# Seven products of half blocks in place of eight in the binary feed-forward of a fused layer

## What was changed

The feed-forward is done for two pairs at a time (a group). The two pairs' convolved rows form a matrix of 2 x 2 blocks (pair by half of the contraction), the signs another of 2 x 2 blocks (half of the contraction by half of the output), and seven products of blocks give the four quarters of the output (Winograd's form of Strassen's scheme). A product is 8 matmuls of 512 columns: 4 blocks of the contraction, high and low part. The four sums of the left blocks (s1 to s4) are made by VectorE for each group, the four of the signs (t1 to t4) by GpSimd once, from signs of half size, so that the scale is doubled. Three banks are kept; p2 is summed on p1, p7 and p4 on p6, p3 on p5, and what has to be read in between is read into p1_sum, rest12, rest21 and rest22. Tensors are placed anew in SBUF. At the start the second x is loaded into another buffer, the output weights are turned after the second part of q and k instead of before it, and the bias row has a semaphore of its own. At the change of stages the order of the engines' work is a new one.

```diff
+PRODUCTS = ("p1", "p6", "p2", "p5", "p7", "p3", "p4")
+OPERANDS = {"p1": ("a11", "b11"), "p6": ("s2", "t2"), "p2": ("a12", "b21"), "p5": ("s1", "t1"),
+            "p7": ("s3", "t3"), "p3": ("s4", "b22"), "p4": ("a22", "t4")}
+USED_BY = {a: p for p, (a, b) in OPERANDS.items()}
+HIGHS = ("a11", "a12", "s2", "s1", "s3", "s4", "a22")
+SUMS = ("s1", "s2", "s3", "s4")
...
-VALS_AT = WQK_AT + 64 * KB
+VALS_AT = WQK_AT + 64 * KB + 32
...
+            def load_x1(u, c):
+                if live(u - 1, QUADS):
+                    if c == 0:
+                        sp.wait_ge(rest_in, 3 * u - 2)
+                        sp.wait_ge(result_ready, 4 * u - 3)
+                    else:
+                        sp.wait_ge(rest_in, 3 * u - 1)
+                        sp.wait_ge(rest22_out, u)
+                sp.wait_ge(x1_stored, 16 * (2 * u + c + 1))
+                sp.dma_start(x1_res[:, c, :, :].rearrange("p q j -> p (q j)"), x1_d[2 * u + c]).then_inc(x1_in[c], 16)
+
+            def store_result(u, c):
+                sp.wait_ge(result_ready, 4 * u + 3 + c)
+                sp.dma_start(out_rows[2 * u + c], result[:, c, :]).then_inc(out_stored[c], 16)
+
+            def group(u):
+                for c in range(2):
+                    if live(u + 2, QUADS):
+                        load_window(2 * u + 4 + c, u + 2, c)
+                    if live(u + 1, QUADS):
+                        load_x1(u + 1, c)
+                    if live(u + 2, QUADS):
+                        load_conv_bias(2 * u + 4 + c, u + 2, c)
+                for c in range(2):
+                    store_result(u, c)
...
                     load_x(0, 0, 0)
+                    load_x(1, 0, 1)
...
+            def mix_signs(n):
+
+                out, one, other, op = (("t3", "b22", "t1", ALU.subtract), ("t2", "t3", "b11", ALU.add),
+                                       ("t1", "t1", "b11", ALU.subtract), ("t4", "b21", "t2", ALU.subtract))[n]
+                if n == 0:
+                    pool.wait_ge(sign_plain, 4)
+                    pool.wait_ge(qkv_acc, 6 * QUADS)
+                else:
+                    pool.wait_ge(sign_mixed, n)
+                nc.gpsimd.tensor_tensor(sign[out][:, :, :], sign[one][:, :, :].bitcast(F32),
+                                        sign[other][:, :, :].bitcast(F32), op).then_inc(sign_mixed, 1)
...
+            def low_block(u, name):
+                pool.wait_ge(blk_high, len(HIGHS) * u + HIGHS.index(name) + 1)
+                source = {"a11": halves(0, 0), "a12": halves(0, 1), "a22": halves(1, 1)}.get(name)
+                if source is None:
+                    source = sums[name][:, :, :]
+                nc.gpsimd.tensor_tensor(blk_lo[name][:, :, :], source, blk_hi[name][:, :, :].bitcast(F32),
+                                        ALU.subtract).then_inc(blk_low[name], 1)
+
+            def rest_of_first(u):
+                pool.wait_ge(p1_out, u + 1)
+                pool.wait_ge(x1_in[0], 16 * (u + 1))
+                pool.wait_ge(x1_in[1], 16 * (u + 1))
+                if live(u - 1, QUADS):
+                    pool.wait_ge(result_ready, 4 * u)
+                for rest, c, half in ((rest12, 0, 1), (rest21, 1, 0)):
+                    nc.gpsimd.tensor_tensor(rest[:, :].rearrange("p (j q) -> p j q", q=PH),
+                                            p1_sum[:, :].rearrange("p (j q) -> p j q", q=PH),
+                                            x1_res[:, c, :, half * (NJ // 2):(half + 1) * (NJ // 2)].rearrange("p q j -> p j q"),
+                                            ALU.add).then_inc(rest_in, 1)
+
+            def rest_of_last(u):
+                pool.wait_ge(rest22_out, u + 1)
+                nc.gpsimd.tensor_tensor(rest22[:, :], rest22[:, :], p1_sum[:, :], ALU.add).then_inc(rest_in, 1)
+
+            def group(u):
+                rest_of_first(u)
+                if live(u + 1, QUADS):
+                    low_block(u + 1, "a11")
+                if live(u + 2, QUADS):
+                    window_low_part(2 * u + 4, u + 2, 0)
+                if live(u + 1, QUADS):
+                    low_block(u + 1, "a12")
+                rest_of_last(u)
+                if live(u + 2, QUADS):
+                    window_low_part(2 * u + 5, u + 2, 1)
+                if live(u + 1, QUADS):
+                    for name in ("s2", "s1", "a22"):
+                        low_block(u + 1, name)
...
+            def first_out(u):
+                act.wait_ge(prod_acc, done(u, "p1"))
+                if live(u - 1, QUADS):
+                    act.wait_ge(rest_in, 3 * u)
+                nc.scalar.activation(p1_sum[:, :], sum_a[:, :], ACT.Copy, scale=scale2[:, 0:1]).then_inc(p1_out, 1)
+
+            def group(u):
+                if isinstance(u, int) and u == 0:
+                    act.wait_ge(scaled, 1)
+                first_out(u)
+                if live(u + 1, QUADS):
+                    high_block(u + 1, "a11")
+                if live(u + 2, QUADS):
+                    window_high_part(2 * u + 4, u + 2, 0)
+                if live(u + 1, QUADS):
+                    high_block(u + 1, "a12")
+                if live(u + 2, QUADS):
+                    window_high_part(2 * u + 5, u + 2, 1)
+                if live(u + 1, QUADS):
+                    for name in HIGHS[2:]:
+                        high_block(u + 1, name)
...
+            def add_sums(u, *names):
+                for name in names:
+                    k = SUMS.index(name)
+                    if live(u - 1, QUADS):
+                        dve.wait_ge(blk_low[name], u)
+                    if isinstance(u, int) and u == 0 and k == 0:
+                        dve.wait_ge(sign_plain, 4)
+                    if k == 0:
+                        dve.wait_ge(conv_added, 4 * u + 4)
+                        one, other, op = halves(1, 0), halves(1, 1), ALU.add
+                    if k == 1:
+                        dve.wait_ge(s_added, 4 * u + 1)
+                        one, other, op = sums["s1"][:, :, :], halves(0, 0), ALU.subtract
+                    if k == 2:
+                        one, other, op = halves(0, 0), halves(1, 0), ALU.subtract
+                    if k == 3:
+                        dve.wait_ge(s_added, 4 * u + 2)
+                        one, other, op = halves(0, 1), sums["s2"][:, :, :], ALU.subtract
+                    nc.vector.tensor_tensor(sums[name][:, :, :], one, other, op).then_inc(s_added, 1)
...
+            def rest_of_second(u):
+                dve.wait_ge(prod_acc, done(u, "p6"))
+                dve.wait_ge(rest_in, 3 * u + 1)
+                scaled_sum(rest12[:, :], sum_b[:, :], rest12[:, :]).then_inc(rest12_out, 1)
+
+            def rest_of_fifth(u):
+                dve.wait_ge(prod_acc, done(u, "p5"))
+                dve.wait_ge(x1_in[1], 16 * (u + 1))
+                if live(u - 1, QUADS):
+                    dve.wait_ge(result_ready, 4 * u - 2)
+                scaled_sum(by_phase(rest22[:, :]), by_phase(sum_c[:, :]), x1_half(1, 1)).then_inc(rest22_out, 1)
+
+            def quarter(u, name):
+                if name == "c11":
+                    dve.wait_ge(prod_acc, done(u, "p2"))
+                    dve.wait_ge(x1_in[0], 16 * (u + 1))
+                    if live(u - 1, QUADS):
+                        dve.wait_ge(out_stored[0], 16 * u)
+                    last = scaled_sum(by_phase(result[:, 0, 0:BANK]), by_phase(sum_a[:, :]), x1_half(0, 0))
+                if name == "c22":
+                    dve.wait_ge(prod_acc, done(u, "p7"))
+                    dve.wait_ge(rest_in, 3 * u + 3)
+                    if live(u - 1, QUADS):
+                        dve.wait_ge(out_stored[1], 16 * u)
+                    last = scaled_sum(result[:, 1, BANK:], sum_b[:, :], rest22[:, :])
+                if name == "c12":
+                    dve.wait_ge(prod_acc, done(u, "p3"))
+                    dve.wait_ge(rest12_out, u + 1)
+                    last = scaled_sum(result[:, 0, BANK:], sum_c[:, :], rest12[:, :])
+                if name == "c21":
+                    dve.wait_ge(prod_acc, done(u, "p4"))
+                    dve.wait_ge(rest_in, 3 * u + 2)
+                    last = scaled_sum(result[:, 1, 0:BANK], sum_b[:, :], rest21[:, :])
+                last.then_inc(result_ready, 1)
+
+            def group(u):
+                coming = live(u + 1, QUADS)
+                if coming:
+                    turn_conv(2 * u + 2, u + 1, 0)
+                    add_conv_bias(2 * u + 2, u + 1, 0)
+                rest_of_second(u)
+                quarter(u, "c11")
+                if coming:
+                    turn_conv(2 * u + 3, u + 1, 1)
+                    add_conv_bias(2 * u + 3, u + 1, 1)
+                rest_of_fifth(u)
+                if coming:
+                    add_sums(u + 1, "s1", "s2")
+                quarter(u, "c22")
+                if coming:
+                    add_sums(u + 1, "s3", "s4")
+                quarter(u, "c12")
+                if coming:
```

(219 more changed lines are left out.)

157 lines of the change are left out of this document (75 added, 82 removed).

## The program it belongs to

```python
def cond(x, e):                        # one 64x64 matrix for each of 128 sequences
    att = softmax(mlp(e)); agg_w = einsum('bk,koi->boi', att, weight)
    return einsum('boi,bih->boh', agg_w, x) + (att @ bias_k)[:, :, None]
def attn(y):                           # 8 heads of 64, causal, S=64, hidden 1024
    q, k, v = split(y @ w_qkv.T + b_qkv)
    ...
    return vals @ w_o.T + b_o
def conv(x, c):                        # 9 taps over the 1024 columns, 4 groups of 16 channels
    return conv1d(x, weight, pad=4) + (c @ c_weight.T)[:, :, None] + bias[None, :, None]
def ffn(x):                            # kernel is 1024x1024 of 0 and 1
    return scale * (x @ (kernel * 2.0 - 1.0))
x = x + attn(cond(x, cond_128))        # x: 128 x 64 x 1024, float32
x = x + ffn(conv(x, cond_128))
```

## Baseline

| | us |
|---|---|
| median of 3 runs | 2391.41 (2390.13 to 2392.15) |
| profiled execution | 2389.16 |
| its span | 2387.4 |
| TensorE busy (matmul) | 2319.2 (97%) |
| VectorE busy | 1207.4 (51%) |
| GpSimd busy | 723.7 (30%) |
| ScalarE busy | 326.4 (14%) |

### One profiled run, no edit

The page is one execution under the profiler, slowest core; times in us unless marked ns, Lnnn a source line. Parts: engine busy times, 40 slices in busy tenths (PEclk is TensorE's granted clock), DMA queues, the critical chain, the costliest instruction groups (busy, mean ns, idle before and its releaser), DMA issues.

```text
span 2387.4 us, 52356 instructions
## 1 busy us (share of the span) xinstructions
PE 2319.2 (97%) x21158; PEld 2049.0 (86%) x21158; DVE 1207.4 (51%) x1982; ACT 326.4 (14%) x556; POOL 723.7 (30%) x469
## 2 busy tenths in 40 slices
PE   6999999999999999999999999999589999999999
PEld 5898889988889988899888999888478888888887
DVE  4255544555445555445554455555454454444444
ACT  3101100110100111001100001010112222222221
POOL 1122222222222322222222223223244444444443
PEclk8999999999999999999999999999799999999999
DMA  6121222111221112222112221123255555555554
GB/s 215 60 68 58 73 71 75 67 59 58 86 75 62 64 58 82 66 71 67 58 63 80 76 66 60 57 73 85 69 150 155 162 157 160 157 159 157 161 160 127
DMA packets 156133, 228.44 MB, mean 96 GB/s; under 512 B 27620, under 2 KB 110564, under 8 KB 155876
## 3 DMA queue, kind: packets, MB, share of 16 engines
q1 hardware_dynamic: 155948, 225.50, 30.7%
HBM read 155.96 MB, written 69.47 MB: 94 GB/s over the span
## 4 chain that ended last, share of the span: by engine, by line
PE 95%; DMA 1%; SPq 1%; issue 1%; DVE 1%; POOL 1%; ACT 0%; POOLq 0%; DVEq 0%; ACTq 0%
PE qkv_ps L1070 31%; PE qkv_ps L1210 20%; PE qkv_ps L1080 15%; PE vo_ps L1121 15%; PE y_ps L1193 7%; PE y_ps L1049 3%; PE vo_ps L1110 2%; PE score_ps L1097 1%; POOL conv_lo L553 0%; SPq L383 0%; SPq L325 0%; DMA rows_z<-in_L_attn_w_qkv_dram 0%; PE y_ps L1021 0%; DMA bo_sb<-in_L_attn_b_o_dram 0%; DMA x_res<-in_x_dram 0%
## 5 line engine op out<-in xcount | busy, mean ns | idle before, releaser
L1070 PE MATMUL qkv_ps<-y_hi,wqk_hi 128*128 128x256 f32 x2048 | 583.5, 285 | 3.1 <-DVE qk_t L785 2.6
L1070 PE MATMUL qkv_ps<-y_lo,wqk_hi 128*128 128x256 f32 x2048 | 576.3, 281 | 0.0
L1070 PE MATMUL qkv_ps<-y_hi,wqk_lo 128*128 128x256 f32 x2048 | 575.7, 281 | 0.0
L1210 PE MATMUL qkv_ps<-signs,conv_hi 128*128 128x512 f32 x1024 | 409.2, 400 | 16.1 <-POOL conv_lo L553 16.1
L512 POOL TENSOR_TENSOR y_lo<-y_sum,y_hi 128x512 fp32r<-128x512 f32 x128 | 163.0, 1296 | 814.5 <-ACT y_hi L629 814.5
L1210 PE MATMUL qkv_ps<-signs,conv_lo 128*128 128x512 f32 x1024 | 407.3, 398 | 0.0
L1070 PEld LDWEIGHTS qkv_ps<-y_hi,wqk_hi 128*128 128x128 f32 x2048 | 386.5, 189 | 9.8 <-issue 3.3
L1070 PEld LDWEIGHTS qkv_ps<-y_lo,wqk_hi 128*128 128x128 f32 x2048 | 386.9, 189 | 1.2
L1070 PEld LDWEIGHTS qkv_ps<-y_hi,wqk_lo 128*128 128x128 f32 x2048 | 387.1, 189 | 0.0
L946 DVE SCALAR_TENSOR_TENSOR result<-qkv_ps,scale_sb,x_res 128x512 f32<-128x512 f32 x128 | 146.8, 1149 | 254.9 <-PE qkv_ps L1210 254.9
L1210 PEld LDWEIGHTS qkv_ps<-signs,conv_hi 128*128 128x128 f32 x1024 | 194.4, 190 | 61.8 <-POOL conv_lo L553 10.2
(11 more groups left out here) (133 smaller groups left out, 3029.7 us busy)
## 6 DMA issues: line engine op xcount, KB each, us to landing
x_sb<-in_x_dram SPq DMA_DIRECT2D x64, 512.0 KB, 4.2
x_res<-in_x_dram SPq DMA_DIRECT2D x64, 512.0 KB, 4.6
x_d<-x SPq DMA_DIRECT2D x64, 512.0 KB, 3.0
win<-x_d SPq DMA_DIRECT2D x512, 64.0 KB, 2.9
x_res<-x_d SPq DMA_DIRECT2D x64, 512.0 KB, 4.3
out_dram<-result SPq DMA_DIRECT2D x64, 512.0 KB, 3.0
aggb_sb<-aggb_d SPq DMA_DIRECT2D x64, 64.0 KB, 4.0
convb_sb<-convb_d SPq DMA_DIRECT2D x64, 64.0 KB, 3.6
```

Of the source, the lines that this page charges most:

```text
L1070: last = pe.matmul(qkv_ps[i % 2][:, half * 2 * P:(half + 1) * 2 * P], w[:, h, cols], y[:, slot, h, :], start=(n == 0), stop=(n == 3 * HC - 1))
L1210: last = pe.matmul(ffn_ps[b][:, :], m[:, c, p].rearrange("p g o -> p (g o)"), signs[:, p, b * BANK:(b + 1) * BANK], start=(n == 0), stop=( ...
```

## Timing with the edit

The kernel now needs 3.6% more time.

The changed kernel takes 2475.62 us (median of 4 runs, 2472.74 to 2481.44), 1.0355 times the kernel before (95% interval 1.0336 to 1.0374). The profiled execution has a span of 2479.7 us against 2387.4.

What follows compares the result with a forecast made beforehand. The prediction took TensorE to set the second stage's end, with most of the matmul saving lost to waits for VectorE. From 2391 us it took 8 for the stage and 5 for the start: 2378 us, range 2345 to 2416.

Steps and rivals of the forecast that it cites:

- the bias addition at 0.69 us: VectorE's second-stage chain before p3: adding the second convolution's bias was priced at 2 x 0.69 us.
- the sums of blocks at 0.70 us each: VectorE before p4: two sums of blocks and c22 at 0.70 us each, making 7.2 us after p2; products cover 5.6.
- From the end of p2 until p5 is read: VectorE before p3: c11, turning the second convolution, its bias and reading p5 take 5.1 us; p5 and p7 cover 3.7.
- The contrary case that it named: VectorE's block sums at 1.11 us beside GpSimd: 1.2 us more per group, 38 in all, 2416 us; slower by over 0.2%: 0.31.
- the 20.4 that were forecast: Second stage: a group takes about 20.4 us after waits, against 20.70 before; the stage gives some 8 us.
- 18.8 us: TensorE in the second stage: a group's time with eight matmuls fewer, before added waits, against 20.70 us.
- eight matmuls fewer: TensorE in the second stage: 56 matmuls instead of 64 save 1.87 us per group, 58 us over some 31 groups.
- VectorE's order: Second stage: VectorE's program order ahead of p3 and p4 turns about 1.6 of the 1.87 us saved into a wait.
- the change of stages: Between the stages: no net difference, as scores come earlier but GpSimd has four large sums of signs to make.
- The start: Kernel's start: output weights' first turn no longer waits for the bias row, second x comes early; 5 us gained for both.

## Looking back

### Why the prediction was wrong

The forecast was 2378 us, a little faster; the kernel takes 2475.62, 84 us slower.

**The main cause.** The change gives VectorE, per two pairs, six more operations of 512 columns that read two SBUF operands, beside the four bias additions that it had, and it makes GpSimd busy for 74% of the second stage in place of 48%. Where one of these VectorE operations falls beside a GpSimd operation, one waits for the other: the bias addition went from 0.69 to 1.53 us on average, sums and low parts took up to 1.66, GpSimd's low parts of 512 columns up to 1.74 in place of 1.29. Two of the bias additions lie between the end of product p2 and the start of product p3, which waits until VectorE has read p5 out of the same bank; TensorE waits there for 3.4 us, and a group of two pairs takes 24.1 us and not 20.7. Cutting GpSimd's work to a few columns gave 2380.07 us; leaving all work in place and reading one of VectorE's operands from PSUM gave 2385.97. Either takes away some 90 us or more, where 84 were lost: without this contention the change is a small gain.

The Trainium skill says this outright in SBUF — State Buffer, section "Who interferes with whom": a VectorE instruction with two SBUF inputs contends with a GpSimd instruction that reads SBUF, and one with at most one SBUF input, outside the 2-port performance modes, does not. The trace agrees: 1.53 against 0.69 us for the bias addition, and 0.74 for the scaled sums from PSUM whether GpSimd works beside them or not.

**The step that failed.** The forecast took the bias addition at 0.69 us and the sums of blocks at 0.70 us each, from rows with little or no GpSimd work beside them. GpSimd was busy for 48% of the second stage before, but none of the 98 bias additions from 1800 to 2300 us overlaps a GpSimd operation. One pair of them in the kernel before, VectorE's line and GpSimd's around it (start us, us):

```profile
2006.94 1.29 DVE L934 TENSOR_TENSOR conv<-conv_sum,convb_sb 128x512 f32<-128x512 f32 x2
2002.34 2.42 POOL L545 TENSOR_TENSOR win_lo<-win,win_hi 128x1032 fp32r<-128x1032 f32 x1 [1.77 <-ACT win_hi L665]
2008.38 2.54 POOL L553 TENSOR_TENSOR conv_lo<-conv,conv_hi 128x512 fp32r<-128x512 f32 x2 [3.61 <-ACT conv_hi L674]
```

From the end of p2 until p5 is read the forecast counted 5.1 us; in one traced group of the changed kernel it took 7.0, and the two bias additions were 3.54 of it and not 1.38. The contrary case that it named had the right direction, slower sums with GpSimd busy beside them, but at 1.11 us, for three operations only, and at 2416 us. That price was itself a sign of the cause: the multiplication of the scores took 1.10 us once, where it began beside a GpSimd operation, and 0.69 the other 63 times:

```profile
1674.95 1.10 DVE L819 TENSOR_TENSOR scores<-scores,row_inv 128x512 f32<-128x512 f32 x1
1672.91 2.58 POOL L519 TENSOR_TENSOR x_res<-x_res,bo_sb 128x1024 f32<-128x1024 f32 x1 [1.07 <-DMA x_res<-in_x_dram]
```

The forecast did not ask which of the operations on the chain to p3 read two SBUF operands.

**A term that was missing.** The wait ahead of p3, 3.4 us on average, is followed in most groups by matmuls at half the clock: 0.43 us apart, granted clock 0.50, for 5 to 14 matmuls. That costs another 1.5 us a group on average. With GpSimd's work cut the wait is 1.5 us, and the clock stays at 1.00. A group is 3.7 us longer than the 20.4 that were forecast: about 1.8 more of waiting ahead of p3, 1.5 of the clock and 0.6 of waits ahead of p4 and p6, less 0.2, as the matmuls took 18.64 us and not 18.8.

**What was right.** That TensorE bounds the stage and that eight matmuls fewer save 1.87 us or a little more for two pairs: with GpSimd's work cut, the second convolution turned and biased ahead of c11, and the windows issued ahead of the x1 loads, a group takes 18.64 us, TensorE is busy for 500.00 of 500 us, and the kernel takes 2313.24. That VectorE's order, c11 (the first quarter of the output) ahead of the second convolution, turns about 1.6 us of the saving into a wait: it is 1.5 ahead of p3 with GpSimd's work cut, in a group of 20.8 us (20.4 forecast). That the change of stages is even: by the difference that is left, some 3 us were gained there and at the end.

**What was too small.** The start, 5 us forecast, gave 10.1: the last matmul of q and k starts at 1631.3 us, not at 1641.4. Which of the changes at the start gave how much was not run.

**What was not seen.** Behind the wait of VectorE's order stands a second one, of 2.2 us. The load of a window (the convolution's input) is queued behind the load of x1 (the rows that the result is added to), which waits for c11; ScalarE makes the high parts of the sums behind that window, VectorE makes the quarter c21 behind the low parts, and the next group's p6 waits for c21. With GpSimd's work cut, changing VectorE's order as well cost 10 us (2390.49 against 2380.07 us); with the windows issued ahead of the x1 loads too the kernel took 2313.24. With GpSimd's full work these two moves are worth only 28 us (2447.77), where VectorE is busy for 21.4 us a group, its waiting beside GpSimd counted in, and TensorE's matmuls need 18.64.

### What to carry to other kernels

When work is moved from a full engine to idle ones, price it beside what the others will be doing, not from rows where they stood still: look for VectorE operations with two SBUF operands, and count GpSimd's time against them. Here one operand in PSUM made both engines independent, in a run that leaves that operand's values out; what it costs to bring them there was not measured. And where several engines and a transfer queue run fixed programs in a ring, taking one wait away can give nothing until the next one goes too.

### What was not expected of the hardware

- In the pair read here the two engines do not share at a reduced rate: one finishes first. In the changed kernel a sum of two SBUF operands started at 2123.08 us, 0.14 after a GpSimd low part of 1032 columns; it took 2.8 us and ended 0.5 after the low part, which had taken 2.40 us, as it does alone. The Trainium skill calls the shared ports an exclusive lock held for the whole instruction (SBUF — State Buffer, section "SBUF: two separate sides"), and this pair agrees.
- A scaled sum of 512 columns from PSUM takes 0.74 us when its SBUF operand is contiguous (`rest`) and 1.07 to 1.16 when that operand is strided (`x_res`).
- A wait of 3.6 us brought TensorE's granted clock to 0.50 for the next 14 matmuls; waits of 1.5 us left it at 1.00, and waits of 2.2 us (GpSimd's work cut, VectorE's order changed) brought it down after 5 of some 23 groups.
